# Flamingo-style pair of gated layers on eight cores: LayerNorm sums taken with the residual adds, 16-bit turns of the quantised codes, a fourth FFN tile, and new orders for loads and engines

## The chip, the cores and the metric

The kernel runs on the 8 cores of one Trainium2 chip. Every core has 4 of the 32 batches of 128 tokens and a copy of all weights; the cores exchange nothing. The metric is the device time in microseconds of the slowest core, over several runs. Each core has a TensorE (PE, matmuls), a VectorE (DVE), a ScalarE (ACT), a GpSimd (POOL) and a SyncE (SP), which only issues transfers; 16 DMA engines move the data.

## The reference, cut to what matters

Four residual steps, each with a gate `tanh(g)` and each on a LayerNorm of `x` (mean and variance over 1024 features, epsilon 1e-5):

```
x = x + tanh(g_xattn[0]) * softmax(ln(x) @ ctx.T) @ ctx
x = x + tanh(g_ffn[0])   * 2 * sum_h (8*softmax(ln(x)@Wr.T + br))[h] * (ln(x) @ A[h].T) @ B[h].T
x = x + tanh(g_xattn[1]) * softmax((ln(x)@Wq.T + bq) @ (ctx@Wk.T + bk).T / 32) @ ctx
x = x + tanh(g_ffn[1])   * int8_ffn(ln(x))
```

In the last step the activations are quantised for every token: `q = round(xs / scale)`, with `scale = max|xs| / 127`, once for the gate product, once for the up product (each with its own smoothing row `inv_gate`, `inv_up`), and once more for the product behind the SiLU (`inv_inter`), where 512 features go down to 1024. Shapes on a core: x 4 x 128 x 1024, ctx 4 x 128 x 1024, Wq and Wk 1024 x 1024, the FFN weights 1024 x 512 twice and 512 x 1024.

## The kernel before, in words

**Tiling.** A batch of 128 tokens is one tile: tokens on the partitions, 1024 features along them. Steps carry the batch number b = 0 to 3. Products that need the features on the partitions get their operand turned by TensorE (128x128 blocks against an identity) and copied from PSUM by ScalarE.

**The long product.** The query side of the second attention is folded into the key side: for each block of 128 features the kernel computes `kT` (chunks 0 to 7, weights Wk, all 512 tokens) and then `gT = Wq.T @ kT` (chunks 8 to 23, weights Wq, 256 tokens a chunk, so the 8 Wq blocks are loaded twice). Each of the 24 chunks is 0.5 MB of weights. To keep the precision every operand is split in a high and a low part: ScalarE copies the chunk to `w_hi` (L438), VectorE subtracts and gives `w_lo` (L742), and TensorE does three products (L563, L564, L565) for each of 8 feature blocks. In the tables of orders `project.N` is one such block: `project.8` to `project.15` are chunk 1. Three buffers `w_raw` hold chunks on their way: SyncE issues chunk i when `w_lo` of chunk i-3 has been made (L291).

**Everything else between.** Steps of attention 0 (`turn1`, `scores0`, `turn_probs0`, `pv0`), of the LoRA-like layer (`turn2`, `low`, `route`, `turn_low`, `lora`) and of attention 1 (`turn3`, `scores1`, `turn_probs1`, `pv1`) stand between the blocks of the long product, and the FFN of batch 0 too. After the last block come the second attention of batches 2 and 3 and the FFN of batches 1 to 3; this end of the program is called the tail here.

**What sets the order.** `SCHEDULE` holds, by hand or by a planner, one string of steps for each engine, and each engine runs its string in order; semaphores join them. A step has work on several engines under the same name: `weights.9` is ScalarE's L438 and VectorE's L742 for chunk 9. SyncE has no string; its transfers are written out in code (L303 to L340).

**LayerNorm.** For norms 1 to 3 VectorE runs two `bn_stats` (L789), one `bn_aggr` (L791) and adds epsilon (L792); GpSimd takes the power -0.5 (L356); VectorE normalises (L797). For norm 4 the sum of x comes with the residual add (L881, with an accumulated sum) and ScalarE squares the deviations with an accumulated sum (L489).

**FFN.** VectorE and GpSimd make the two smoothed copies (L921, L384), VectorE finds the scales (L912), ScalarE multiplies and adds `1.5 * 2**23`, which rounds (L494, L498), TensorE turns the codes as f32 in two halves (L571), ScalarE copies them as bf16 (L504), and two products of 8 blocks follow (L700). The two code tensors of a batch are turned into the same two PSUM banks, one after the other. SiLU and the second quantisation are on VectorE, GpSimd and ScalarE (L933 to L942, L389, L393, L514); then the turn, the copy (L518), the down product (L720), the scaling (L953) and the residual add (GpSimd L400, for the last batch VectorE L959). There are three FFN tiles; batch 3 uses batch 0's again (`REUSED`).

**Loads.** Small constants and the row `ii_bc` (inv_inter, one row of 512 copied to 128 partitions) come near the start under one semaphore: `small` (L423, ScalarE) waits for all four of these transfers. Five more such rows (`inv_gate`, `inv_up`, `s_wgate`, `s_wup`, `s_wdown`; 2 MB as they land) are issued one after the other in the middle (L330). The FFN weights are converted to bf16 on their way by transfers from GpSimd's queue (L370, L371, L375).

## Time and profile before

| | us |
|---|---|
| time, median of 3 runs | 219.8 (218.78 to 220.86) |
| span of the slowest core in the profiled execution | 222.5 |
| span of the fastest core in it | 209.4 |
| TensorE busy in the slowest core | 180.5 (81%) |
| VectorE busy | 151.5 (68%) |
| ScalarE busy | 95.5 (43%) |
| GpSimd busy | 55.5 (25%) |

The page shows no time of the profiled execution besides its span from first to last instruction, 222.5 us, which is 2.7 us over the median of the runs. Engines' busy times overlap. A matmul's duration in the trace is from its start to its modelled end, and matmuls overlap: how fast they go shows in the distance between starts. The granted clock is given as a share of 2.4 GHz.

### The profile page before, as it was taken

The page shows a single profiled execution, that of the slowest core. Times are in us where ns is not written, and L with a number is a line of the kernel's source. Part 1 is how long each engine was busy: PE and PEld are TensorE (multiplying, and loading weights), DVE is VectorE, ACT ScalarE, POOL GpSimd, SP SyncE. Part 2 cuts the span into 40 slices and gives each one's busy share as a digit, 9 for nine tenths or more (in the row PEclk, how much of TensorE's full clock was granted, in tenths as well). Part 3 has the DMA queues.
Part 4 walks back from the last instruction along what each step waited for, and adds up shares of the span by engine and source line. Part 5 has one row for each costly group of instructions (what it writes and reads, how often), then busy time and mean ns, then how long its engine had stood idle before and what let it go on. Part 6 is the DMA issues. An engine that isn't in the chain of part 4 may idle for free.

```text
span 222.5 us, 2969 instructions; the slowest of 8 cores (209.4 to 222.5 us)
## 1 busy us (share of the span) xinstructions
PE 180.5 (81%) x1132; PEld 151.7 (68%) x1132; DVE 151.5 (68%) x277; ACT 95.5 (43%) x169; POOL 55.5 (25%) x48
## 2 busy tenths in 40 slices
PE   0496389999999899999999980079999987888871
PEld 0375278888887689899999970079996975444430
DVE  0675069378889768687584730098967986999875
ACT  2660067531345335435434300244575537678430
POOL 1001024400304100423020020014003520887491
PEclk9999859999999999999999996559999999999998
DMA  5997979360203120234898999973200000020025
GB/s 118 299 320 208 248 241 306 123 269 1 94 3 115 75 81 25 94 99 133 121 230 179 275 129 195 245 179 101 94 3 0 0 3 0 1 94 0 4 95 189
DMA packets 12447, 27.77 MB, mean 125 GB/s; under 512 B 1680, under 2 KB 4752, under 8 KB 12432
## 3 DMA queue, kind: packets, MB, share of 16 engines
q1 hardware_dynamic: 9824, 24.43, 35.5%
q0 software_dynamic: 2608, 3.15, 10.5%
q8 instruction: 9, 0.15, 0.3%
q14 instruction: 6, 0.05, 0.1%
HBM read 28.62 MB, written 2.10 MB: 138 GB/s over the span
## 4 chain that ended last, share of the span: by engine, by line
PE 34%; DVE 24%; DMA 20%; ACT 7%; issue 6%; SPq 5%; POOL 2%; DVEq 0%; POOLq 0%; ACTq 0%
DMA w_raw<-in_w_chunks_dram 13%; DMA ii_bc<-in_inv_inter_dram 7%; DVE w_parts L742 6%; PE kg L563 6%; PE kg L564 6%; PE kg L565 6%; PE single L589 3%; PE double L571 3%; ACT w_parts L438 3%; DVE sm L912 3%; DVE stats L789 2%; SPq L304 2%; DVE xn L797 2%; DVE ffn_tiles L909 2%; DVE ffn_tiles L921 2%
## 5 line engine op out<-in xcount | busy, mean ns | idle before, releaser
L563 PE MATMUL kg<-kT_parts,w_parts 128*128 128x256 f32 x128 | 38.6, 302 | 13.7 <-DVE w_parts L742 13.7
L742 DVE TENSOR_TENSOR w_parts<-w_raw,w_parts 128x1024 fp32r<-128x1024 f32 x23 | 31.2, 1358 | 25.9 <-ACT w_parts L438 25.8
L356 POOL TENSOR_TENSOR rstd<-var_eps,minus_half 128x1 f32<-128x1 f32 x16 | 11.8, 739 | 122.6 <-DVE var_eps L792 97.2
L564 PE MATMUL kg<-kT_parts,w_parts 128*128 128x256 f32 x128 | 36.5, 285 | 0.0
L565 PE MATMUL kg<-kT_parts,w_parts 128*128 128x256 f32 x128 | 36.5, 285 | 0.0
L563 PEld LDWEIGHTS kg<-kT_parts,w_parts 128*128 128x128 f32 x128 | 24.8, 194 | 14.5 <-DVE w_parts L742 14.1
L563 PE MATMUL kg<-ctxT_parts,w_parts 128*128 128x512 f32 x64 | 27.3, 426 | 8.7 <-DVE ctxT_parts L753 8.7
L438 ACT ACTIVATE w_parts<-w_raw 128x1024 fp32r<-128x1024 f32 x23 | 24.3, 1057 | 16.8 <-DMA w_raw<-in_w_chunks_dram 16.8
L564 PE MATMUL kg<-ctxT_parts,w_parts 128*128 128x512 f32 x64 | 25.9, 404 | 0.0
L565 PE MATMUL kg<-ctxT_parts,w_parts 128*128 128x512 f32 x64 | 25.8, 402 | 0.0
L564 PEld LDWEIGHTS kg<-kT_parts,w_parts 128*128 128x128 f32 x128 | 24.8, 194 | 0.3
L565 PEld LDWEIGHTS kg<-kT_parts,w_parts 128*128 128x128 f32 x128 | 24.8, 194 | 0.0
L563 PEld LDWEIGHTS kg<-ctxT_parts,w_parts 128*128 128x128 f32 x64 | 12.5, 196 | 12.0 <-issue 8.7
L362 POOL TENSOR_TENSOR ctx_parts<-ctx_raw,ctx_parts 128x1024 fp32r<-128x1024 f32 x4 | 10.8, 2691 | 26.4 <-ACT ctx_parts L431 26.4
L789 DVE BATCH_NORM_STATS2 stats<-xs 128x6 f32<-128x512 f32 x24 | 15.4, 682 | 1.7 <-DMA xs<-in_x_dram 1.6
L460 ACT ACTIVATE xT<-double 128x512 f32<-128x512 f32 x16 | 8.7, 594 | 15.5 <-PE double L571 15.5
L565 PEld LDWEIGHTS kg<-ctxT_parts,w_parts 128*128 128x128 f32 x64 | 12.6, 197 | 2.8
L453 ACT ACTIVATE gT<-kg 128x256 f32<-128x256 f32 x16 | 6.2, 385 | 18.9 <-PE kg L565 18.9
L564 PEld LDWEIGHTS kg<-ctxT_parts,w_parts 128*128 128x128 f32 x64 | 12.6, 197 | 2.1
L589 PE MATMUL single<-ctxT_raw,xT 128*128 128x128 f32 x64 | 9.6, 314 | 4.5 <-ACT xT L460 4.5
L589 PEld LDWEIGHTS single<-ctxT_raw,xT 128*128 128x128 f32 x64 | 9.2, 226 | 5.1 <-ACT xT L460 4.9
L797 DVE TENSOR_SCALAR xn<-xs,mv,rstd 128x1024 f32<-128x1024 f32 x12 | 11.5, 961 | 1.6 <-POOL rstd L356 1.6
(151 smaller groups left out, 356.4 us busy)
## 6 DMA issues: line engine op xcount, KB each, us to landing
w_raw<-in_w_chunks_dram SPq DMA_DIRECT2D x23, 512.0 KB, 5.6
ctxT_raw<-in_ctx_T_dram SPq DMA_DIRECT2D x8, 256.0 KB, 8.3
xs<-in_x_dram SPq DMA_DIRECT2D x4, 512.0 KB, 9.8
ctx_raw<-in_ctx_dram SPq DMA_DIRECT2D x4, 512.0 KB, 9.5
out_dram<-xs SPq DMA_DIRECT2D x8, 256.0 KB, 2.0
...
```

The costliest lines, as they stand in the source:

```text
L356: nc.gpsimd.tensor_tensor(rstd[:, b, n:n + 1], var_eps[:, b, n:n + 1], minus_half[:, :], ALU.pow).then_inc(ln_rstd[n].sem, 1)
L362: nc.gpsimd.tensor_tensor(ctx_parts[b][:, 1, :], ctx_raw[:, b % 2, :], ctx_parts[b][:, 0, :].bitcast(F32), ALU.subtract).then_inc(ctx_lo_d ...
L438: nc.scalar.activation(w_hi[:, i % 2, :, :].rearrange("p k m -> p (k m)"), w_raw[:, i % RAW, :], ACT.Copy).then_inc(w_hi_done.sem, 1)
L460: nc.scalar.activation(xT[:, b % 2, 4 * h:4 * h + 4, :].rearrange("p k t -> p (k t)"), banks(b, h), ACT.Copy).then_inc(copied[name].sem, 1)
L563: nc.tensor.matmul(bank, w_hi[:, i % 2, k, :], of_hi, start=(k == 0), stop=False)
L564: nc.tensor.matmul(bank, w_hi[:, i % 2, k, :], of_lo, start=False, stop=False)
L565: ins = nc.tensor.matmul(bank, w_lo[:, i % 2, k, :], of_hi, start=False, stop=(k == KD - 1))
L571: ins = nc.tensor.transpose(bank[:, k * P:(k + 1) * P], src[:, (4 * h + k) * P:(4 * h + k + 1) * P], ident[:, :])
L589: ins = nc.tensor.matmul(single[b % 2][:, 0:P], xT[:, b % 2, k, :], ctxT_raw[:, k, b * P:(b + 1) * P], start=(k == 0), stop=(k == KD - 1))
L742: nc.vector.tensor_tensor(w_lo[:, i % 2, :, :].rearrange("p k m -> p (k m)"), w_raw[:, i % RAW, :], w_hi[:, i % 2, :, :].rearrange("p k m ...
L789: ins = nc.vector.bn_stats(stats[:, b, n, 6 * h:6 * h + 6], xs[:, b, h * HALF:(h + 1) * HALF])
L797: nc.vector.tensor_scalar(dst, xs[:, b, :], mv[:, b, n, 0:1], rstd[:, b, n:n + 1], ALU.subtract, ALU.mult).then_inc(ready.sem, 1)
```

## The change

- **Norms 2 and 3** are done as norm 4 was: the residual adds x1, x2, x3 (now L893, L922, L940) all leave the sum of x; VectorE makes `neg_mean` (L855); ScalarE squares the deviations with a sum (L525, step names `mean2`, `mean3`, `mean4` in its string); VectorE makes variance plus epsilon (L861). Only norm 1 keeps `bn_stats`. All squares write one scrap buffer, so each waits for the one before.
- **Turns as 16-bit words.** `2**14` more is added in rounding, so that the low 16 bits of each f32 word hold the code with an offset. TensorE turns every second bf16 word (`[:, 0::2]`) against a bf16 identity, 8 blocks into one bank, and ScalarE reads the bank as int16, 1024 wide in one instruction (L540) instead of two of 512. Gate and up codes now have a bank each and don't wait for each other. GpSimd makes the bf16 identity at the start.
- **Fourth FFN tile.** Batch 3 gets a tile of its own where `w_raw` and `w_parts` lie (free when the long product is over).
- **Loads as steps.** SyncE has a string too. Every row has a semaphore of its own and is waited for only where it is used; `small` waits for 3 transfers and no longer for `ii_bc`; the three FFN weight loads are separate GpSimd steps with their own semaphores.
- **New orders** for all engines.

The number of chunks and their products are the same (`SHARED` is 0).

The core of the diff:

```diff
-        ffn_tiles = sb("ffn_tiles", [P, 2, 4 * D])
+        kT_room = sb("kT_room", [P, 2, 4 * D])
+        w_room = sb("w_room", [P, 7 * D])
+        ffn = [kT_room[:, 0, :], ctx_room[:, :], kT_room[:, 1, :], w_room[:, 0:4 * D]]
+        codes_bits_g, codes_bits_u, inter_bits = ([t.bitcast(BF16)[:, 0::2] for t in ts] for ts in (codes_g, codes_u, xs_i))
...
-            for dst, src in ((gates[:, 0:2], g_xattn), (gates[:, 2:4], g_ffn), (br_bc[:, :], router_b), (ii_bc[:, :], inv_inter)):
-                sp.dma_start(dst, src.partition_broadcast(P)).then_inc(small_loaded, 16)
+            def load_small(_):
+                for dst, src in ((gates[:, 0:2], g_xattn), (gates[:, 2:4], g_ffn), (br_bc[:, :], router_b)):
+                    sp.dma_start(dst, src.partition_broadcast(P)).then_inc(small_loaded, 16)
...
-                    nc.gpsimd.dma_start(wuT[:, :, :], w_up_T.rearrange("(k p) i -> p k i", p=P)).then_inc(ffn_loaded, 16)
-                    nc.gpsimd.dma_start(wdT[:, :, :], w_down_T.rearrange("(k p) d -> p k d", p=P)).then_inc(ffn_loaded, 16)
+                    nc.gpsimd.dma_start(wuT[:, :, :], w_up_T.rearrange("(k p) i -> p k i", p=P)).then_inc(wu_loaded, 16)
+                elif n == 1:
+                    nc.gpsimd.dma_start(wgT, w_gate_T.rearrange("(k p) i -> p k i", p=P)).then_inc(wg_loaded, 16)
+                else:
+                    nc.gpsimd.dma_start(wdT[:, :, :], w_down_T.rearrange("(k p) d -> p k d", p=P)).then_inc(wd_loaded, 16)
...
+            def squares(n):
+                def square(b):
+                    act.wait_ge(mean_done[n].sem, mean_done[n].at(b))
+                    if last_squares:
+                        act.wait_ge(last_squares[0].sem, last_squares[0].at(last_squares[1]))
+                    last_squares[:] = [squares_done[n], b]
+                    nc.scalar.activation(deviations[:, :], xs[:, b, :], ACT.Square, bias=neg_mean[:, b, n:n + 1],
+                                         accum_out=sq_sum[:, b, n:n + 1]).then_inc(squares_done[n].sem, 1)
...
-                    for h in range(NH):
-                        act.wait_ge(turned[name].sem, turned[name].at(b, h + 1))
-                        nc.scalar.activation(dst[b][:, 4 * h:4 * h + 4, :].rearrange("p k t -> p (k t)"), ffn_bank[b][h],
-                                             ACT.Identity, bias=-ROUND).then_inc(copied[name].sem, 1)
+                    act.wait_ge(turned[name].sem, turned[name].at(b))
+                    nc.scalar.activation(dst[b].rearrange("p k t -> p (k t)"), ffn_bank[b][h].bitcast(I16), ACT.Identity,
+                                         bias=-BIAS16).then_inc(copied[name].sem, 1)
...
+            def turn_bits(src, n, bank, ev):
+                out16 = bank.bitcast(BF16)
+                for k in range(n):
+                    ins = nc.tensor.transpose(out16[:, k * P:(k + 1) * P], src[:, k * P:(k + 1) * P], ident16[:, :])
+                ins.then_inc(ev.sem, 1)
...
-                nc.vector.tensor_tensor(xs[:, b, :], double[b % 2][:, :, :].rearrange("p h n -> p (h n)"), xs[:, b, :],
-                                        ALU.add).then_inc(x2_done.sem, 1)
+                nc.vector.scalar_tensor_tensor(xs[:, b, :], double[b % 2][:, :, :].rearrange("p h n -> p (h n)"), 1.0, xs[:, b, :],
+                                               ALU.mult, ALU.add, accum_out=x_sum[:, b, 2:3]).then_inc(x2_done.sem, 1)
```

SyncE's new string, the one new table:

```
first.0 ctxT.0 x.0 first.1 ctxT.1-6 w.1 ctxT.7 w.2 x.1 bias.0 small.0 ii.0 ctx.0 x.2 ctx.1 w.3 x.3 w.4-5 ctx.2 down.0
up.0 w.6-9 ctx.3 w.10-13 row.0 w.14-17 row.1-2 w.18-19 row.3 w.20 row.4 w.21-23 store.0-7
```

How instructions move, at the three places that the prediction speaks of. First, SyncE's queue from the second tiles of x on, before (`w_raw` is a chunk; the five rows of L330 stand together):

```order
L321 DMA xs<-in_x_dram 128x1024 x2
L297 DMA ctx_raw<-in_ctx_dram 128x1024 x2
L291 DMA w_raw<-in_w_chunks_dram 128x1024 x13
L330 DMA ctxT_raw<-in_inv_gate_dram 128x1024
L330 DMA ctxT_raw<-in_inv_up_dram 128x1024
L330 DMA ctxT_raw<-in_s_wgate_dram 128x512
L330 DMA ctxT_raw<-in_s_wup_dram 128x512
L330 DMA ctxT_raw<-in_s_wdown_dram 128x1024
L291 DMA w_raw<-in_w_chunks_dram 128x1024 x6
L340 DMA out_dram<-xs 128x512 x8
```

After, the same stretch of SyncE's queue:

```order
L317 DMA w_raw<-in_w_chunks_dram 128x1024 x4
L323 DMA ctx_raw<-in_ctx_dram 128x1024
L317 DMA w_raw<-in_w_chunks_dram 128x1024 x4
L356 DMA ctxT_raw<-in_inv_gate_dram 128x1024
L317 DMA w_raw<-in_w_chunks_dram 128x1024 x4
L356 DMA ctxT_raw<-in_inv_up_dram 128x1024
L356 DMA ctxT_raw<-in_s_wgate_dram 128x512
L317 DMA w_raw<-in_w_chunks_dram 128x1024 x2
L356 DMA ctxT_raw<-in_s_wup_dram 128x512
L317 DMA w_raw<-in_w_chunks_dram 128x1024
L356 DMA ctxT_raw<-in_s_wdown_dram 128x1024
L317 DMA w_raw<-in_w_chunks_dram 128x1024 x3
```

The five rows, L330 before and L356 now, are spread over seven chunk loads: the first stands behind chunk 13 and the last ahead of chunk 21, where all five stood between chunks 17 and 18.

Second, GpSimd's queue about the FFN weight loads, before:

```order
L362 TENSOR_TENSOR ctx_parts<-ctx_raw,ctx_parts 128x1024
L356 TENSOR_TENSOR rstd<-var_eps,minus_half 128x1
L362 TENSOR_TENSOR ctx_parts<-ctx_raw,ctx_parts 128x1024
L356 TENSOR_TENSOR rstd<-var_eps,minus_half 128x1 x2
L370 DMA wuT<-in_w_up_T_dram 128x8x512
L371 DMA wdT<-in_w_down_T_dram 128x4x1024
L356 TENSOR_TENSOR rstd<-var_eps,minus_half 128x1 x2
L375 DMA ctx_raw<-in_w_gate_T_dram 128x8x512
L356 TENSOR_TENSOR rstd<-var_eps,minus_half 128x1 x2
```

After:

```order
L392 TENSOR_TENSOR ctx_parts<-ctx_raw,ctx_parts 128x1024
L386 TENSOR_TENSOR rstd<-var_eps,minus_half 128x1 x2
L399 DMA wuT<-in_w_up_T_dram 128x8x512
L392 TENSOR_TENSOR ctx_parts<-ctx_raw,ctx_parts 128x1024
L386 TENSOR_TENSOR rstd<-var_eps,minus_half 128x1 x3
L405 DMA wdT<-in_w_down_T_dram 128x4x1024
L386 TENSOR_TENSOR rstd<-var_eps,minus_half 128x1 x3
L403 DMA ctx_raw<-in_w_gate_T_dram 128x8x512
L386 TENSOR_TENSOR rstd<-var_eps,minus_half 128x1
L412 TENSOR_TENSOR kT_room<-kT_room,ctxT_raw 128x1024
```

`wuT` moves ahead of the last split of ctx, `wdT` (the down weights) is parted from it by four instructions, and `ctx_raw<-in_w_gate_T` (the gate weights) still comes last.

Third, ScalarE at the start, before (L423 is `small`, L460 the copy of the first turned x, L449 the first kT, L438 chunk preparation):

```order
L416 ACTIVATE w_parts<-w_raw 128x512
L419 ACTIVATE ctxT_parts<-ctxT_raw 128x512
L416 ACTIVATE w_parts<-w_raw 128x512
L419 ACTIVATE ctxT_parts<-ctxT_raw 128x512 x2
L438 ACTIVATE w_parts<-w_raw 128x1024
L419 ACTIVATE ctxT_parts<-ctxT_raw 128x512 x5
L423 ACTIVATE gates<-gates 128x4
L460 ACTIVATE xT<-double 128x512 x2
L449 ACTIVATE kT_parts<-kg,bk_col 128x2x256
L438 ACTIVATE w_parts<-w_raw 128x1024
L431 ACTIVATE ctx_parts<-ctx_raw 128x1024
```

After:

```order
L446 ACTIVATE w_parts<-w_raw 128x512
L449 ACTIVATE ctxT_parts<-ctxT_raw 128x512
L446 ACTIVATE w_parts<-w_raw 128x512
L449 ACTIVATE ctxT_parts<-ctxT_raw 128x512 x5
L490 ACTIVATE xT<-double 128x512 x2
L449 ACTIVATE ctxT_parts<-ctxT_raw 128x512
L468 ACTIVATE w_parts<-w_raw 128x1024
L449 ACTIVATE ctxT_parts<-ctxT_raw 128x512
L497 ACTIVATE probs,sm<-single,sm 128x128
L479 ACTIVATE kT_parts<-kg,bk_col 128x2x256
L453 ACTIVATE gates<-gates 128x4
L468 ACTIVATE w_parts<-w_raw 128x1024
```

`small` (L453 now) moves behind the first copy of turned x, the first softmax and the first kT, and stands just ahead of `w_hi` of chunk 2. VectorE in the same place, before (L789 to L792 and L797 are norm 1 of batch 0, L753 the splits of ctx):

```order
L750 TENSOR_TENSOR w_parts<-w_raw,w_parts 128x512
L753 TENSOR_TENSOR ctxT_parts<-ctxT_raw,ctxT_parts 128x512
L750 TENSOR_TENSOR w_parts<-w_raw,w_parts 128x512
L753 TENSOR_TENSOR ctxT_parts<-ctxT_raw,ctxT_parts 128x512 x2
L742 TENSOR_TENSOR w_parts<-w_raw,w_parts 128x1024
L753 TENSOR_TENSOR ctxT_parts<-ctxT_raw,ctxT_parts 128x512 x4
L789 BN_STATS stats<-xs 128x6 x2
L791 BN_AGGR mv<-stats 128x2
L792 TENSOR_SCALAR var_eps<-mv 128x1
L753 TENSOR_TENSOR ctxT_parts<-ctxT_raw,ctxT_parts 128x512
L797 TENSOR_SCALAR xn<-xs,mv,rstd 128x1024
```

After:

```order
L806 TENSOR_TENSOR w_parts<-w_raw,w_parts 128x512
L809 TENSOR_TENSOR ctxT_parts<-ctxT_raw,ctxT_parts 128x512
L846 BN_STATS stats<-xs 128x6 x2
L848 BN_AGGR mv<-stats 128x2
L849 TENSOR_SCALAR neg_mean<-mv 128x1
L850 TENSOR_SCALAR var_eps<-mv 128x1
L868 TENSOR_SCALAR xn<-xs,neg_mean,rstd 128x1024
L806 TENSOR_TENSOR w_parts<-w_raw,w_parts 128x512
L809 TENSOR_TENSOR ctxT_parts<-ctxT_raw,ctxT_parts 128x512 x7
L798 TENSOR_TENSOR w_parts<-w_raw,w_parts 128x1024
```

Norm 1 of batch 0 stood behind seven of the eight splits of ctx, and its L797 behind all; now (L846 to L868) it stands behind the first alone.

## Rows read from the trace of the kernel before

**Rows 1.** Spans and clock of the cores.
```profile
core 1: 222.5 us, clock 0.950
...
core 4: 209.4 us, clock 0.982
```

**Rows 2.** Stretches of core 1 (start:end, length, then busy us of each engine).
```profile
core 1: us, PE busy (x) PEld busy (x) DVE busy (x) ACT busy (x) POOL busy (x), PEclk, DMA share, GB/s
8.60:20.00 11.40, 10.57 (x36) 7.65 (x36) 8.11 (x13) 5.40 (x8) 0.69 (x1) 1.00 0.93 277
20.00:30.00 10.00, 4.42 (x23) 3.70 (x24) 1.46 (x5) 2.00 (x5) 0.17 (x1) 0.82 0.88 242
30.00:70.00 40.00, 40.00 (x213) 34.48 (x213) 31.70 (x60) 17.79 (x32) 9.54 (x7) 0.96 0.42 143
75.00:130.00 55.00, 54.66 (x411) 51.93 (x410) 39.67 (x71) 22.55 (x46) 9.62 (x9) 1.00 0.57 129
...
132.50:145.80 13.30, 0.00 (x0) 0.00 (x0) 1.20 (x2) 1.54 (x3) 0.00 (x0) 0.62 1.06 217
...
169.50:220.10 50.60, 41.21 (x249) 26.91 (x247) 44.87 (x88) 26.76 (x46) 29.04 (x20) 1.00 0.10 36
...
0.00:40.00 40.00, 25.00 (x105) 20.05 (x106) 19.72 (x33) 17.59 (x28) 6.84 (x11) 0.91 0.83 244
```

**Rows 3.** Waits of TensorE in core 1, the longest, and core 4's two.
```profile
PE kg L563 <- DVE w_parts L742: 13.7, 2, 13.4
...
PE single L589 <- ACT xT L460: 4.5, 1, 4.5
...
PE kg L563 <- DVE w_parts L742: 7.8, 2, 7.2
```

**Rows 4.** SyncE's issues about the rows (start us, us, what).
```profile
111.21 0.67 SPq L330 DMA_DIRECT2D ctxT_raw<-in_inv_gate_dram  x1
...
115.05 41.24 SPq L291 DMA_DIRECT2D w_raw<-in_w_chunks_dram  x6
```

**Rows 5.** Chunk loads issued at 98:102, 108:111, 116:121: us to landing.
```profile
w_raw<-in_w_chunks_dram SPq DMA_DIRECT2D x1, 512.0 KB, 6.2
...
w_raw<-in_w_chunks_dram SPq DMA_DIRECT2D x1, 512.0 KB, 11.5
...
w_raw<-in_w_chunks_dram SPq DMA_DIRECT2D x1, 512.0 KB, 25.7
```

**Rows 6.** ScalarE waits for the constants; TensorE at two clocks: timeline.
```profile
28.00 0.20 ACT L423 ACTIVATE gates<-gates 128x4 f32<-128x4 f32 x1 [12.15 <-DMA ii_bc<-in_inv_inter_dram]
...
28.74 3.78 PE L589 MATMUL single<-ctxT_raw,xT 128*128 128x128 f32 x16 [4.50 <-ACT xT L460]
...
45.39 1.95 PE L589 MATMUL single<-ctxT_raw,xT 128*128 128x128 f32 x16
...
147.97 1.65 PE L571 MATMUL single<-ident,xn 128*128 128x128 f32 x8
...
156.14 1.04 PE L571 MATMUL single<-ident,xn 128*128 128x128 f32 x8
```

**Rows 7.** Groups by line: norm statistics, squares, residual add with a sum.
```profile
L789 DVE BATCH_NORM_STATS2 stats<-xs 128x6 f32<-128x512 f32 x24 | 15.4, 682 | 1.7 <-DMA xs<-in_x_dram 1.6
...
L489 ACT ACTIVATE deviations<-xs,sm 128x1024 bf16<-128x1024 f32 x4 | 4.6, 1147 | 3.6 <-DVE sm L890 3.6
...
L881 DVE SCALAR_TENSOR_TENSOR xs<-double,sm,xs 128x1024 f32<-128x1024 f32 x3 | 3.8, 1279 | 0.5 <-PE double L603 0.5
```

**Rows 8.** VectorE in the tail: a norm beside a GpSimd operation, timeline.
```profile
173.24 2.65 DVE L797 TENSOR_SCALAR xn<-xs,mv,rstd 128x1024 f32<-128x1024 f32 x1
```

**Rows 9.** TensorE: two products of a Wq chunk, timeline; one 512 wide, chain.
```profile
155.78 0.28 PE L563 MATMUL kg<-kT_parts,w_parts 128*128 128x256 f32 x1
155.90 0.28 PE L564 MATMUL kg<-kT_parts,w_parts 128*128 128x256 f32 x1
...
35.20 0.23 PE kg L564
```

347 lines of the change are left out of this document (183 added, 164 removed).

## The prediction

> **What bounds the kernel now.** I first looked at the cores side by side. They do the same work, and yet core 1 needs 222.5 us and core 4 only 209.4 [rows 1]. Something that isn't computation costs up to 13 us. Then I read what TensorE waits for [rows 3]: 13.4 us in one piece for `w_lo` of a chunk in core 1, 7.2 in core 4, and 4.5 near the start for the first copy of turned x. The table of stretches [rows 2] then gives three regimes. From 30 to 70 us TensorE is busy 40.00 of 40.00, from 75 to 130 it is busy 54.66 of 55: there it is the bound, and VectorE (31.7 of 40, 39.7 of 55) has room. From 132.5 to 145.8 it does nothing, with the 16 DMA engines full (share 1.06). From 169.5 to 220.1, the tail, VectorE is busy 44.87 of 50.6 and TensorE 41.21: VectorE's queue is the bound, and it has only 5.7 us of gaps.
>
> The long hole comes from the order of transfers. SyncE issues the five rows from 111.21 on and the next chunk at 115.05, behind them [rows 4], while two FFN weight loads from GpSimd's queue are under way. A chunk takes 6.2 us to land alone, 11.5 beside the FFN weights, and 25.7 behind the rows as well [rows 5]. It is chunk 18 that comes too late; chunks are issued three ahead, which covers less than that.
>
> At the start, `small` on ScalarE waits 12.15 us for `ii_bc`, a row that isn't needed before the tail [rows 6]. Behind it in the queue stands the copy of turned x that TensorE waits for.
>
> **The change part by part**, summed against core 1's span of 222.5.
>
> *Rows and FFN weights apart: -15.0, +2.* The wait of 13.4 goes [rows 3]. So does the slow clock behind it: the granted clock is at 1.2 GHz after the hole, and eight turns take 1.65 us where they take 1.04 at 2.4 [rows 6]. That is 0.6, and nine products beside them lose about 1 more, an estimate: they advance at the same ratio. Together 15.0. What is late next? A Wq chunk is 24 products 0.12 us apart [rows 9], 2.9 us; 16 of them are 46 us, and the steps that the new string puts between them (two `low`, three `scores`, two `lora`, four `pv`, ten turns) some 25 more, an estimate from their groups: 4.4 us a chunk. A chunk load is issued three chunks ahead, so it has 11 us until ScalarE wants it and some 14 until TensorE does. Beside FFN loads it needs 11.5 [rows 5]; with one 0.5 MB row ahead of it, an estimate of 3 to 4 us more, from 0.5 MB at half of the 244 GB/s of the start [rows 2]. By the new order the first row should meet the end of `wuT`, rows two to four nothing, and the gate weights only the last two or three chunks. So most loads come in time, and one or two are late by a microsecond. The bounds are 0 and 13.4, the whole wait given back in pieces; I take 2, near the low end, because the cover is about as long as the row of 11.5.
>
> Here the Trainium skill has a rule that speaks against the change: "DMA: Bandwidth & Descriptors", section "SWDGE vs HWDGE vs iDMA", says that transfers from GpSimd and from SyncE feed different queues of the same DMA engines, which serve them in turn, so a chunk beside an FFN load gets about half. The trace agrees: 6.2 becomes 11.5 [rows 5]. By the rule alone three FFN loads at three times slow more chunks than two together did, which would make it 214. That is the second rival below.
>
> *The start: -8.2, +4.* Between 8.6 and 30 us TensorE is idle 0.8 + 5.6 = 6.4 us [rows 2], and the scores after the wait go at the low clock: 3.78 us where the next batch's take 1.95, so 1.8 [rows 6]. Together 8.2. What comes in its place: VectorE now does norm 1 of batch 0 ahead of seven splits of ctx. Two `bn_stats` are 1.4 us [rows 7]; with the small ones, GpSimd's power and the norm I estimate 3.4. And x, 0.5 MB, is fetched ahead of the ctx pieces, which is 2 us at 244 GB/s, beside the 3.4 and not on top. The splits then pace chunk 0, while before TensorE took chunk 1 between. I take 3 of 3.4. Then `down` and `up`, the LoRA weights, are now issued behind a wait for ctx 0; 9.3 and 9.8 MB (of 1.05 million bytes) stand up to their ends, so at 244 GB/s [rows 2] they land at 40 and 42 us, just where `low.0` and ScalarE's `split_up` want them: 1 us, between 0 and 4. `small` itself waits for transfers with 4.5 MB ahead of them, as before, which is 19 to 20 us at that rate, and TensorE has chunk 1 to do until about 25: nothing.
>
> *Norm sums: 0.* VectorE loses 16 `bn_stats` of 0.68, 10.9 us [rows 7], and the aggregations, and gets small operations back; x2 now costs the 1.28 of x3 [rows 7]. ScalarE gets 8 squares of 1.15, 9.2 us [rows 7], and their reads of the sum. All of it lies in the stretch where TensorE is full [rows 2], which hides it, so it gains nothing; none of it lies in the tail, where VectorE is the bound, since norm 4 worked like this already. If a square stands ahead of a chunk's `w_hi` and the chunk is late by it, it costs up to 1.3 us each; the reserve of three chunks takes that. Bounds: -2 and +10; I take 0.
>
> *16-bit turns: -0.4.* Eighty f32 turns advance at about 0.11 us (a group of 8 takes 1.04, its last one ending late) [rows 6]. No row shows a bf16 turn: between no gain and half. Some 16 lie inside TensorE's stretch, 0.9 us at most; the others lie in the tail, beside VectorE. The copy of 1024 words replaces two of 512: no change. I take 0.4, between 0 and 0.9.
>
> *Tail: -2.7.* One norm (norm 3 of batch 3, 2.65 us beside a GpSimd operation [rows 8]) moves out of the tail into the covered stretch. The gaps of 5.7 us stay: batch 0's gate product now comes after the long product, which opens two gaps of 1 to 2 us, and independent banks and the fourth tile close others. The fourth tile by itself gives nothing: VectorE was never waiting for the old one in the tail. Bounds for the tail: 0 and -7 (norm and most gaps).
>
> Sum: 222.5 - 15.0 + 2 - 8.2 + 4 - 0.4 - 2.7 = 202.2 us of span. The profiled execution lies 2.7 over the median of the runs. Part of that is the waiting that now goes, so I take off half, 1.2: **201.0 us**, 8.6% less than 219.8.
>
> As a cross-check: core 4, with half of the stall, is at 209.4; without its 7.2 and the slow clock behind it (1.6 again) it would be at 200.6 [rows 1, 3].
>
> **Rivals.**
>
> *Start at the low clock (207).* TensorE now gets its blocks of chunk 0 one by one. If these gaps keep the clock at 1.2 GHz, the scores' rows give a factor of 2 [rows 6]: the first 12 blocks, of 0.68 us (three products of 0.23 [rows 9]), cost 8 us more; about 2 of that the start pays already, an estimate: +6. For it: the clock fell to 0.82 on average in 20:30 with short waits [rows 2]. Against: in 8.6:20 the record has it at full [rows 2] while ctx pieces trickled in too. The Trainium skill, "TensorE: Matmul & The Clock Gate", section "HAM oscillation", warns of matmul bursts between DMA waits that restart at half rate each time; in this trace only the two long waits did that [rows 2, 6].
>
> *The stall comes back in pieces (214).* The bytes are the same, and cover is thin. If every late chunk costs and the 13.4 all return: 201 + 13 = 214. Against: from 75 to 130 us the DMA share is 0.57 [rows 2], so there is room in time.
>
> *Slower: ScalarE's queue (223).* The squares wait for x, and `w_hi` of a chunk stands behind them in the same queue. If all eight put a chunk late by the add, the mean and the square, 1.28 + 1.15 [rows 7] and some 0.4 for the small operations, 2.8 us each, 22 us come on top: 223. It decides from 2.3 us lost at each of eight. Against: chunks are prepared two ahead.
>
> *Tail tighter (193).* If the new order closes VectorE's 5.7 us of gaps and the mid waits vanish too: 201 - 8.
>
> **How the numbers follow.** Forecast 0.62 (own range 196 to 206), low clock 0.14, stall in pieces 0.12, tighter tail 0.08, slower 0.04. Range 194 to 212: it takes in the first two, most of the third and the upper part of the fourth. About 1% can be told from no change here; within 1% and slower come only from the tails of the last two: faster by over 1% 0.94, within 1% 0.02, slower 0.04.
>
> **What would show it.** In the profile after: no wait of TensorE for `w_lo` above 3 us; chunk loads that never need over 16 us; no wait of ScalarE for `ii_bc`; the cores' spans within 6 us instead of 13; VectorE busy near 140 us and ScalarE near 105; a tail from the last `w_lo` to the last add of 47 to 50 us with VectorE still the fuller engine; TensorE busy 165 to 173. It is wrong if TensorE idles over 5 us in the middle, if the low clock lasts beyond 16 us at the start, or if the tail falls below 45.

## The result, and the profile after

The changed kernel takes 199.96 us (median of 4 runs, 199.25 to 200.99), the kernel before beside it on the same chip 220.33 (218.78 to 221.51). The ratio is 0.9081, with a 95% interval of 0.9021 to 0.9140: 9.2% faster. Comparisons here leave out executions in which one die ran slower, at a lower clock than the other, or that took over 1.5% more than the kernel's fastest.

The cores of the profiled execution, with their spans and granted clocks:

```profile
core 5: 195.0 us, clock 0.991
core 6: 197.8 us, clock 0.991
```

These are the fastest and the slowest: they lie 2.8 us apart, where they lay 13.1 apart [rows 1]. By the page TensorE is busy 172.8 us, 87% of the span of core 6:

```profile
PE 172.8 (87%) x1128; PEld 145.3 (73%) x1132; DVE 133.9 (68%) x269; ACT 103.8 (52%) x177; POOL 53.6 (27%) x49
```

Next the stretches of core 6, in the columns of [rows 2]:

```profile
8.60:20.00 11.40, 7.64 (x31) 6.08 (x30) 8.10 (x15) 6.85 (x11) 0.55 (x1) 1.00 0.87 282
20.00:30.00 10.00, 10.00 (x53) 8.48 (x52) 6.86 (x18) 3.98 (x8) 0.55 (x1) 1.00 0.98 336
30.00:70.00 40.00, 40.00 (x224) 34.43 (x223) 25.48 (x52) 20.84 (x37) 10.00 (x7) 1.00 0.41 126
75.00:130.00 55.00, 54.64 (x423) 52.40 (x422) 33.47 (x67) 30.34 (x58) 7.90 (x10) 1.00 0.77 188
130.00:145.00 15.00, 15.00 (x128) 14.54 (x127) 12.18 (x21) 9.17 (x17) 5.15 (x4) 1.00 0.67 118
146.30:195.10 48.80, 38.67 (x245) 23.38 (x247) 41.65 (x85) 26.92 (x39) 28.37 (x19) 0.97 0.10 37
```

The hole of 13.3 us is gone: from 20 to 145 us TensorE hardly rests. The DMA share from 75 to 130 us has gone from 0.57 to 0.77, and from 1.06 to 0.67 where the hole was [rows 2]. VectorE has lost 6 us of work both in 30:70 and in 75:130; ScalarE took some of it. In the start's first row TensorE has only 7.64 of 11.4, where it had 10.57; in the second it has all 10, where it had 4.42.

TensorE's longest waits in core 6 (total, times, longest):

```profile
PE kg L606 <- DVE ctxT_parts L809: 8.0, 1, 8.0
PE double L614 <- DVE xn L868: 3.8, 1, 3.8
PE kg L646 <- DVE probsT_lo L883: 2.1, 1, 2.1
```

There is no wait for `w_lo` among them [rows 3]. The first is the start, until the first block of ctx is ready. The second has grown: it is the turn of batch 0's x, which now stands behind one block of the long product (1.6 to 3.8 us in the eight cores). When the loads were issued, on GpSimd and on SyncE, core 6:

```profile
78.35 1.09 POOL L399 DMA_DIRECT2D wuT<-in_w_up_T_dram  x1 [16.54 <-PE kg L608]
...
95.22 0.82 POOL L405 DMA_DIRECT2D wdT<-in_w_down_T_dram  x1
...
129.91 0.92 POOL L403 DMA_DIRECT2D ctx_raw<-in_w_gate_T_dram  x1
```

```profile
87.75 0.43 SPq L356 DMA_DIRECT2D ctxT_raw<-in_inv_gate_dram  x1
...
119.49 0.43 SPq L356 DMA_DIRECT2D ctxT_raw<-in_s_wdown_dram  x1
```

The lines of `wuT` and `wdT` are the ones to keep in mind. In core 1 before, they were issued at 104.3 and 105.4:

```profile
104.28 1.08 POOL L370 DMA_DIRECT2D wuT<-in_w_up_T_dram  x1
105.35 0.76 POOL L371 DMA_DIRECT2D wdT<-in_w_down_T_dram  x1
```

That is, the change parts them, and also has them issued 26 and 10 us earlier.

### The profile page after: what moved, and what is told of

Read it like the earlier page. It is cut to its first block, busy times and chain, and to the rows that moved or that the text cites. A ratio compares the mean times of both kernels' runs of the same rounds, so it can differ in the third digit from the quotient of the medians.

```text
span 197.8 us, 2981 instructions; the slowest of 8 cores (195.0 to 197.8 us)
## 1 busy us (share of the span) xinstructions
PE 172.8 (87%) x1128; PEld 145.3 (73%) x1132; DVE 133.9 (68%) x269; ACT 103.8 (52%) x177; POOL 53.6 (27%) x49
## 4 chain that ended last, share of the span: by engine, by line
PE 69%; DVE 13%; DMA 10%; ACT 5%; issue 1%; POOL 1%; SPq 0%; DVEq 0%; ACTq 0%; POOLq 0%
PE kg L606 14%; PE kg L607 13%; PE kg L608 13%; DMA w_raw<-in_w_chunks_dram 6%; DMA xs<-in_x_dram 4%; PE double L614 3%; PE single L667 3%; PE double L708 3%; PE single L634 3%; PE double L750 3%; DVE sm L960 3%; PE single L614 2%; PE double L776 1%; PE double L646 1%; PE double L648 1%; PE double L647 1%
## 5 line engine op out<-in xcount | busy, mean ns | idle before, releaser
L798 DVE TENSOR_TENSOR w_parts<-w_raw,w_parts 128x1024 fp32r<-128x1024 f32 x23 | 28.1, 1221 | 15.4 <-ACT w_parts L468 15.4
L606 PE MATMUL kg<-kT_parts,w_parts 128*128 128x256 f32 x128 | 37.8, 295 | 0.0
L608 PE MATMUL kg<-kT_parts,w_parts 128*128 128x256 f32 x128 | 36.2, 283 | 0.0
L607 PE MATMUL kg<-kT_parts,w_parts 128*128 128x256 f32 x128 | 36.2, 283 | 0.0
L386 POOL TENSOR_TENSOR rstd<-var_eps,minus_half 128x1 f32<-128x1 f32 x16 | 9.5, 597 | 87.6 <-DVE var_eps L861 61.7
L606 PEld LDWEIGHTS kg<-kT_parts,w_parts 128*128 128x128 f32 x128 | 24.6, 192 | 0.5 <-DVE w_parts L798 0.2
L607 PEld LDWEIGHTS kg<-kT_parts,w_parts 128*128 128x128 f32 x128 | 24.5, 191 | 0.2
L608 PEld LDWEIGHTS kg<-kT_parts,w_parts 128*128 128x128 f32 x128 | 24.4, 191 | 0.0
L525 ACT ACTIVATE deviations<-xs,neg_mean 128x1024 bf16<-128x1024 f32 x12 | 13.8, 1152 | 4.6 <-DVE neg_mean L855 4.1
L392 POOL TENSOR_TENSOR ctx_parts<-ctx_raw,ctx_parts 128x1024 fp32r<-128x1024 f32 x4 | 9.9, 2470 | 14.6 <-ACT ctx_parts L461 14.6
L868 DVE TENSOR_SCALAR xn<-xs,neg_mean,rstd 128x1024 f32<-128x1024 f32 x12 | 10.2, 848 | 3.9 <-POOL rstd L386 3.6
L614 PE MATMUL double<-ident,xn 128*128 128x128 f32 x64 | 9.3, 293 | 3.8 <-DVE xn L868 3.8
L614 PEld LDWEIGHTS double<-ident,xn 128*128 128x128 f32 x64 | 8.0, 151 | 5.0 <-DVE xn L868 4.5
L479 ACT ACTIVATE kT_parts<-kg,bk_col 128x512 fp32r<-128x512 f32 x8 | 5.4, 681 | 6.9 <-PE kg L608 6.9
## 6 DMA issues: line engine op xcount, KB each, us to landing
wuT<-in_w_up_T_dram POOLq DMA_DIRECT2D x1, 1024.0 KB, 15.1
```

The lines of the kernel that those rows point to most:

```text
L386: nc.gpsimd.tensor_tensor(rstd[:, b, n:n + 1], var_eps[:, b, n:n + 1], minus_half[:, :], ALU.pow).then_inc(ln_rstd[n].sem, 1)
L392: nc.gpsimd.tensor_tensor(ctx_parts[b][:, 1, :], ctx_raw[:, b % 2, :], ctx_parts[b][:, 0, :].bitcast(F32), ALU.subtract).then_inc(ctx_lo_d ...
L525: nc.scalar.activation(deviations[:, :], xs[:, b, :], ACT.Square, bias=neg_mean[:, b, n:n + 1], accum_out=sq_sum[:, b, n:n + 1]).then_inc( ...
L606: nc.tensor.matmul(bank, w_hi[:, i % 2, k, :], of_hi, start=(k == 0), stop=False)
L607: nc.tensor.matmul(bank, w_hi[:, i % 2, k, :], of_lo, start=False, stop=False)
L608: ins = nc.tensor.matmul(bank, w_lo[:, i % 2, k, :], of_hi, start=False, stop=(k == KD - 1))
```

## The experiments

Each was timed beside the kernel before on its chip, so ratios are what is compared. The times are medians. The last three columns are means over the eight cores of the profiled execution: when the last `w_lo` starts (that of chunk 23), what follows from there, and the span. From one execution to another this mean span varies: between 212.6 and 216.2 us for the kernel before, between 211.8 and 214.7 for a_rows_ffn, within 1.7 us for every other kernel.

| kernel | ratio to before | us | last w_lo | rest | span |
|---|---|---|---|---|---|
| before | 1 | 220.3 | 161.7 | 54.4 | 216.2 |
| b_small | 0.9949 | 219.3 | 159.2 | 54.3 | 213.5 |
| b_rows | 0.9863 | 217.7 | 154.8 | 54.3 | 209.2 |
| b_loads | 0.9873 | 218.2 | 155.6 | 54.4 | 209.9 |
| b_ffn | 0.9461 | 208.2 | 149.7 | 54.4 | 204.1 |
| b_all | 0.9452 | 207.7 | 148.1 | 54.4 | 202.5 |
| a_bn | 0.9387 | 207.2 | 150.9 | 52.9 | 203.8 |
| a_turns2 | 0.9192 | 202.8 | 143.8 | 55.0 | 198.9 |
| a_tile3 | 0.9223 | 203.9 | 143.9 | 55.5 | 199.5 |
| a_xlate | none | 205.6 | 149.2 | 53.1 | 202.3 |
| a_xlate2 | 0.9312 | 205.3 | 147.8 | 52.9 | 200.6 |
| a_rows | 0.9212 | 202.9 | 145.8 | 52.6 | 198.4 |
| a_rows_ffn | 0.9939 | 218.6 | 161.9 | 52.8 | 214.7 |
| after | 0.9081 | 200.0 | 143.8 | 52.9 | 196.7 |

**b_small: the inverse scale on its own semaphore, in the kernel before.**

```
-            for dst, src in (..., (br_bc[:, :], router_b), (ii_bc[:, :], inv_inter)):
+            for dst, src in (..., (br_bc[:, :], router_b)):
+            sp.dma_start(ii_bc[:, :], inv_inter.partition_broadcast(P)).then_inc(ii_loaded, 16)
-                act.wait_ge(small_loaded, 16 * 4)
+                act.wait_ge(small_loaded, 16 * 3)
```

> The kernel before, with the inverse scale of the inner activations (ii_bc) on a semaphore of its own, which GpSimd awaits at batch 0's smoothing; ScalarE's gates await three small loads instead of four. Nothing else differs. Theory (the start's stall is this load): the 12 us wait of ScalarE ends, TensorE goes on with its first projections, and the time falls by 6 to 9 us, to about 212 to 214 us; the middle's stall of some 14 us stays as it is. Rival (the wait at the start covers one for w_lo or ctxT that is nearly as late): the gain is under 3 us, and another wait of the same length stands in its place.

Ratio 0.9949, interval 0.9865 to 1.0032: no change that can be told. The theory named the wait rightly: none for `ii_bc` is left on ScalarE (`small` waits 5.2 to 8.4 us for another of its rows, `br_bc`), and up to 30 us TensorE is busy 20.2 us in the mean of the cores instead of 17.9. But from 30 to 50 us it is busy 18.4 instead of 20.0. ScalarE, then TensorE, in core 3:

```profile
31.71 1.06 ACT L430 ACTIVATE bT_hi<-ffn_tiles 128x1024 fp32r<-128x1024 f32 x1 [4.12 <-DMA ffn_tiles<-in_lora_up_dram]
32.67 1.04 ACT L441 ACTIVATE w_parts<-w_raw 128x1024 fp32r<-128x1024 f32 x1
...
35.03 0.50 PE L566 MATMUL kg<-ctxT_parts,w_parts 128*128 128x512 f32 x1 [1.31 <-DVE w_parts L745]
```

ScalarE now comes sooner to the copy of the LoRA up weights and waits 3.6 to 5.3 us for their load (2.3 at most before); `w_hi` of a chunk stands behind it in the queue. So 1.6 of the 2.3 us are gone again by 50 us: as the rival had it, another wait stands in the place of the first. In the middle the longest wait for `w_lo` is 8.6 us in the mean of the cores, where it was 9.8, but in core 3 it is 13.5 instead of 7.8:

```profile
PE kg L566 <- DVE w_parts L745: 13.5, 1, 13.5
```

The expected 6 to 9 us were wrong.

**b_rows: the five rows one by one behind chunks 13, 17, 17, 19 and 20, in the kernel before.**

```
+            behind = {13: (0,), 17: (1, 2), 19: (3,), 20: (4,)}
+            for i in range(5, CHUNKS):
+                load_chunk(i)
+                for n in behind.get(i, ()):
```

> The kernel before, with the five broadcast rows of SyncE issued one by one behind chunks 13, 17, 17, 19 and 20 instead of all five in a row after chunk 17; the GpSimd loads of the FFN matrices stay where they are, together. Nothing else differs. Theory (the middle's stall is transfers that land late because the rows and the FFN matrices share the queues with the weight chunks): TensorE's waits of 13.7 and 4.5 us for w_lo shrink to under 6 us together, and the time falls by 8 to 12 us, to 208 to 212 us; some is left since the FFN matrices are still issued together. Rival (the stall is the order of the work or VectorE's load, not the loads): less than 3 us goes, 217 us or more.

Ratio 0.9863 (0.9548 to 1.0178), no gain that can be told, and the cores run from 199.8 to 215.5 us. In core 2 the wait for `w_lo` has gone, in cores 0, 5 and 6 there are still 7 to 8 us in one piece; the longest was 6.1 to 13.4 before. The time lies in the rival's range, but its ground doesn't hold: loads are part of the stall, for the mean span is 209.2 and 210.5 us in the two executions, where it was 212.6 to 216.2. But the time is that of the slowest cores: core 5 keeps 8.1 us in one piece, and core 3 has 5.0 us in two and a poor start (TensorE busy 15.1 of the first 30 us).

**b_loads: both of these.**

> Both edits on the kernel before: the inverse scale out of the gates' wait, and the five rows one by one. Orders on the engines, norm sums, turns and tiles are as before. Theory (nearly the whole gain of the change is its loads): 199 to 204 us, at most 4 us from the changed kernel. Rival (the new orders, the norm sums on TensorE and ScalarE or the tail carry a good part): 206 us or more.

Ratio 0.9873 (0.9699 to 1.0047). That falls in the rival's range, and the theory that row and scale loads are nearly the whole gain is dead. The trace says why. In core 7 the DMA engines were full from 110 to 140 us:

```profile
110.00:120.00 10.00, 10.00 (x79) 9.61 (x78) 6.50 (x15) 4.70 (x11) 1.47 (x1) 1.00 1.07 216
120.00:130.00 10.00, 9.67 (x74) 9.08 (x72) 5.25 (x12) 1.35 (x6) 1.43 (x2) 1.00 1.02 197
130.00:140.00 10.00, 5.40 (x32) 5.20 (x32) 3.98 (x7) 2.16 (x3) 0.56 (x1) 0.83 1.01 209
```

The three FFN weight loads (3.1 MB), four of the rows (1.6 MB) and the chunks are issued from 101 us on and all want to move there. Moving the rows alone doesn't empty it.

**b_ffn: wuT ahead of the last split of ctx, wdT behind it, in the kernel before.**

```
-... ctx.2 stats3.0 ctx.3 stats2.2 stats2.3 project.68
+... ctx.2 stats3.0 project.68 ctx.3 project.76 stats2.2 stats2.3
```

> The kernel before, with the FFN weight loads on GpSimd apart: wuT ahead of the last split of ctx (issued near 80 us instead of 104), wdT behind it (near 92 us). The five rows stay together behind chunk 17, and the inverse scale stays in the gates' wait. The edits to the rows alone (1.4% faster) and to rows and inverse scale (1.3%) took away less than half of what was expected of them, and TensorE still waits 5 to 9 us there with the DMA engines full from 104 to 140 us: 1 MB each of wuT, wdT and the gate weights and 2 MB of rows share that stretch with the chunks. Theory (FFN weights issued 25 us earlier, in the stretch where the DMA engines are half idle, are the greater part of the middle's gain): TensorE's wait for w_lo in the middle falls under 4 us in all cores, and the time to 205 to 210 us. Rival (it is the rows): 215 us or more.

208.2 us, ratio 0.9461 (0.9373 to 0.9550), as the theory had it: no wait for `w_lo` in the middle is above 0.9 us in any core. GpSimd's queue and the stretch of the old stall, in core 3:

```profile
78.06 1.08 POOL L370 DMA_DIRECT2D wuT<-in_w_up_T_dram  x1 [1.64 <-PE kg L566]
...
88.53 0.79 POOL L372 DMA_DIRECT2D wdT<-in_w_down_T_dram  x1
```

```profile
130.00:145.00 15.00, 14.30 (x118) 13.88 (x117) 12.65 (x23) 8.64 (x16) 3.64 (x2) 1.00 0.71 158
```

TensorE is busy 14.3 of 15 there, with the five rows still together. Two steps moved in one queue are worth 5.4%.

**b_all: all three edits of loads.**

> The kernel before, with all three edits of loads: inverse scale out of the gates' wait, the five rows one by one, wuT and wdT early and apart. Norm sums, turns, tiles and the engines' other orders are as before. Theory (all of the middle's and the start's gain is loads, and the rest is the 3 us of the tail): 202 to 206 us, no wait of TensorE for w_lo in the middle above 2 us, cores within 5 us of each other. Rival (order and norm sums carry a part in the middle too): a wait above 3 us for w_lo stays, and the time is 208 us or more.

207.7 us, ratio 0.9452 (0.9391 to 0.9514): the rows and the inverse scale add nothing that can be told to the FFN loads. The time lies just outside the theory's 202 to 206 us and below the rival's 208. No wait for `w_lo` in the middle is above 1.2 us, and the cores lie within 5.2 us. TensorE still waits 1.2 to 1.4 us for `low_s` between 50 and 75 us, as before the change and in no core after it. So all the loads are worth some 12 us, and 8 us of the change are something else.

**a_rows and a_rows_ffn: the same from the other side, in the changed kernel.**

```
-up.0 w.6-9 ctx.3 w.10-13 row.0 w.14-17 row.1-2 w.18-19 row.3 w.20 row.4 w.21-23 store.0-7
+up.0 w.6-9 ctx.3 w.10-17 row.0-4 w.18-23 store.0-7
```

and in a_rows_ffn also, on GpSimd:

```
-... var1.3 load_ffn.0 ctx.3 var2.2 var3.0-1 load_ffn.2 var3.2 var2.3 var3.3
+... var1.3 ctx.3 var2.2 var3.0-1 var3.2 var2.3 load_ffn.0 load_ffn.2 var3.3
```

> The changed kernel, with the five rows together again behind chunk 17 in SyncE's list; the FFN matrices stay apart from one another on GpSimd. Theory (it is rows and FFN matrices together that crowd the queues): chunk loads issued near the rows land in 10 to 14 us instead of 5 to 8, there is slack for that, and the time is 200 to 203 us with TensorE waiting up to 3 us for w_lo in the middle. Rival (the rows alone are the stall): a wait of 8 us or more for w_lo comes back, and the time is 207 us or more.

> The changed kernel, with the five rows together behind chunk 17, and wuT and wdT together on GpSimd behind the power of norm 2 of batch 3, as the kernel before had both; with the rows alone together it took 203.6 us. Theory (rows together only hurt beside late FFN weights): the wait for w_lo in the middle comes back with 5 to 12 us, and the time is 208 to 214 us. Rival (the new orders keep TensorE fed whatever the loads do): under 205 us.

Rows together: 0.9212 (0.9029 to 0.9396), an interval that holds the changed kernel's ratio; at most a few us. There is a small loss in the trace: in five of the eight cores TensorE waits 1.2 to 3.2 us for `probs` in the middle. FFN weights late as well: 218.6 us, 0.9939 (0.9894 to 0.9984). Nearly all of the change's gain is gone, and more than the theory gave. The long wait, on TensorE and on ScalarE, core 3:

```profile
138.55 0.47 PE L714 MATMUL double<-ident,probs 128*128 128x128 f32 x1 [15.87 <-ACT probs L497]
```

```profile
135.24 1.06 ACT L468 ACTIVATE w_parts<-w_raw 128x1024 fp32r<-128x1024 f32 x1 [17.00 <-DMA w_raw<-in_w_chunks_dram]
```

How to read the two: TensorE names `probs`, which ends at 138.5, but `probs` itself stands in ScalarE's queue behind a `w_hi` that waited 17.0 us for its chunk, and waits for VectorE, where `w_lo` of the same chunk stands ahead. The name on TensorE's row is only the last link.

**a_bn: norms 2 and 3 by bn_stats again, in the changed kernel.** The means and variances are the same; the eight squares of these norms on ScalarE are left out.

```
+                    if n < 3:
+                        for h in range(NH):
+                            ins = nc.vector.bn_stats(stats[:, b, 6 * h:6 * h + 6], xs[:, b, h * HALF:(h + 1) * HALF])
+                        link(ins)
+                        link(nc.vector.bn_aggr(mv[:, b, :], stats[:, b, :]))
```

> The changed kernel, with the mean and variance of norms 2 and 3 taken by two bn_stats and one bn_aggr on VectorE, in the place of the mean from the add's sum, and without the 8 squares of these norms on ScalarE. VectorE gets some 11 us more, ScalarE 9 us less, all before 150 us. Theory of the prediction (all of it lies beside a full TensorE): 199 to 201 us. Rival (w_lo and the codes of a turn then come late by VectorE's queue; TensorE lost 1.2 us between 50 and 75 us in the kernel before by such a wait, 25.00 of 25 busy here): 202 to 205 us, with waits of TensorE for low_s, xn or w_lo in the middle.

207.2 us, ratio 0.9387 (0.9330 to 0.9444): against the changed kernel's 0.9081 some 6.7 us are lost (0.0306 of 220), 7.1 by the mean spans, all of it ahead of the last `w_lo`. VectorE in core 5, then TensorE:

```profile
100.01 1.23 DVE L934 SCALAR_TENSOR_TENSOR xs<-double,xs 128x1024 f32<-128x1024 f32 x1 [1.04 <-PE double L685]
...
101.28 1.29 DVE L859 BATCH_NORM_STATS2 stats<-xs 128x6 f32<-128x512 f32 x2
...
102.97 1.28 DVE L905 SCALAR_TENSOR_TENSOR xs<-double,sm,xs 128x1024 f32<-128x1024 f32 x1
...
104.29 1.29 DVE L859 BATCH_NORM_STATS2 stats<-xs 128x6 f32<-128x512 f32 x2
...
105.99 2.35 DVE L800 TENSOR_TENSOR w_parts<-w_raw,w_parts 128x1024 fp32r<-128x1024 f32 x2
```

```profile
107.26 0.39 PE L608 MATMUL kg<-kT_parts,w_parts 128*128 128x256 f32 x1 [3.13 <-DVE w_parts L800]
```

Two residual adds fall together, each now with its statistics, and `w_lo` comes 6.0 us after the first of them began. In the changed kernel the same stretch is 2.7 us:

```profile
95.88 1.23 DVE L922 SCALAR_TENSOR_TENSOR xs<-double,xs 128x1024 f32<-128x1024 f32 x1 [1.04 <-PE double L683]
...
98.61 1.22 DVE L798 TENSOR_TENSOR w_parts<-w_raw,w_parts 128x1024 fp32r<-128x1024 f32 x1
```

Both are of core 5. The rival holds. With two shorter waits, 0.7 us for `xn` and 1.1 for `probs`, TensorE is idle 4.9 us longer from 75 to 130 us. The granted clock falls as well after the wait of 3.1, in six of the eight cores, lowest in core 0:

```profile
104.00:108.00 4.00, 4.00 (x19) 4.00 (x20) 1.70 (x2) 0.00 (x0) 0.25 (x1) 0.50 0.65 222
```

VectorE isn't full (33.1 of 45 us from 30 to 75, 36.8 of 55 from 75 to 130), but what counts is what stands in a row ahead of `w_lo`. A reservation: these orders were written for the sums; in the old order (b_all) the same statistics cause no wait for `w_lo` above 1.4 us, so 7 us is what they cost in this order, not in every one.

**a_turns2: each turn of 16-bit words twice.** The output is the same.

```
-                for k in range(n):
+                for k in [*range(n), *range(n)]:
```

> The changed kernel, with each of the 80 turns of a 16-bit block (qx, the gates' and ups' codes, the inner ones) done twice into the same place, so that TensorE spends on them what f32 blocks cost (0.054 us a block twice, against 0.109 us); the output is the same. The kernel before with all three edits of loads leaves 0.945 of the time before, the changed kernel 0.908: some 8 us are not loads, and TensorE is busy 177.8 us there and 173.1 here (mean over the cores). Theory of the prediction (turns are worth 0.4 us, 0.9 at most, since most of them lie beside VectorE in the tail): 200.5 to 201 us. Rival (they stand in the chain of the tail and are worth most of 4.4 us): 202.5 to 204.5 us.

202.8 us, ratio 0.9192 (0.9125 to 0.9258); 2.2 us by the mean spans (198.5 to 199.1 in the five executions, against 196.4 to 196.9 in the four of the changed kernel). The last `w_lo` starts at the same time, so it is all in the tail. VectorE's gaps there, in core 6, the doubled kernel first and the changed one second:

```profile
153.56 0.75 DVE L982 SCALAR_TENSOR_TENSOR kT_room<-double,sm,ctxT_raw 128x512 f32<-128x512 f32 x1 [3.13 <-PE double L750]
```

```profile
152.21 0.75 DVE L982 SCALAR_TENSOR_TENSOR kT_room<-double,sm,ctxT_raw 128x512 f32<-128x512 f32 x1 [2.24 <-PE double L750]
```

The first gap is 0.9 us longer, and three of 0.40 to 0.75 us open at later scalings that had none. Doing eight turns once more costs 0.43 us, and it shows wherever VectorE waits for a chain of turn, copy and product. The time lies in the rival's range, near its lower end. The run doubles TensorE's part alone: what the one wide copy and the bank of its own for each code tensor are worth isn't tested.

**a_tile3: batch 3's FFN tile in batch 0's place again.**

```
-        ffn = [kT_room[:, 0, :], ctx_room[:, :], kT_room[:, 1, :], w_room[:, 0:4 * D]]
+        ffn = [kT_room[:, 0, :], ctx_room[:, :], kT_room[:, 1, :], kT_room[:, 0, :]]
```

> The changed kernel, with batch 3's FFN tile in the place of batch 0's again, as before, instead of where the weight chunks lie; batch 3's norm 4, codes and scaling wait for batch 0's last users of the tile, and on GpSimd, VectorE, ScalarE and TensorE the few steps about it stand in an order without a circle. Theory (VectorE never waits for the tile; the fourth tile is worth nothing): 200 to 201 us. Rival (the tile opens one of the two gaps of 1 to 2 us in the tail): 202 us or more.

203.9 us, ratio 0.9223 (0.9152 to 0.9294); 2.8 us by the mean spans, all in the tail. On GpSimd batch 3's codes now stand behind batch 0's last adds, and start at 175.64 instead of 169.81; both lines below are of this kernel, core 6, the second from VectorE further on:

```profile
175.64 2.14 POOL L414 TENSOR_TENSOR kT_room<-kT_room,ctxT_raw 128x1024 f32<-128x1024 bf16 x1
```

```profile
186.06 0.75 DVE L988 SCALAR_TENSOR_TENSOR kT_room<-double,sm,ctxT_raw 128x512 f32<-128x512 f32 x1 [2.12 <-PE double L752]
```

In the changed kernel the scaling that answers to it starts at 181.89 without a gap. The rival holds. How much is the tile and how much the order that it forces wasn't parted.

**a_xlate and a_xlate2: x of batch 0, its norm and its turn behind the eight pieces of ctx.** The first:

```
-first.0 ctxT.0 x.0 first.1 ctxT.1-6 w.1 ctxT.7 w.2
+first.0 ctxT.0 first.1 ctxT.1-6 w.1 ctxT.7 x.0 w.2
-ctxT.0 stats1.0 norm1.0 ctxT.1-7 weights.1 scores0.0
+ctxT.0-7 weights.1 stats1.0 norm1.0 scores0.0
-project.0 turn1.0 project.1-5 scores0.0 project.6-11 turn_probs0.0 project.12-19
+project.0-11 turn1.0 project.12-13 scores0.0 project.14-15 turn_probs0.0 project.16-19
```

The second also has `weights.2` ahead of batch 0's first scores on ScalarE and VectorE.

> The changed kernel, with x of batch 0, its norm 1 and its turn behind the eight ctx pieces again, on SyncE, VectorE, ScalarE and TensorE. Theory (x ahead of ctx costs TensorE about 3 us of products at the start): the wait of 3 to 4 us behind the first product goes, and the time falls by 2 to 3 us against the changed kernel, to 197 to 198 us. Rival (chunk 1 or x is then late instead, and the idle time only moves): 199 to 202 us, with a wait of 2 us or more for the turned x or for w_lo between 15 and 30 us.

> The kernel with x of batch 0 behind the ctx pieces (205.6 us), with chunk 2's two halves put ahead of batch 0's first scores on ScalarE and VectorE. There TensorE's idle time up to the first turn fell from 11.8 to 8.6 us, but VectorE then waited 4.4 us for the first scores with w_lo of chunk 2 behind them in its queue, TensorE lost 2.8 us for it, and the clock fell. Theory (the 3 us are to be had if nothing stands behind the scores): no wait for w_lo above 1 us before 35 us, 197 to 198.5 us. Rival (whatever comes late at the start, the scores or a chunk, makes up for it): 200 us or more, with another wait of 2 us or more before 35 us.

For a_xlate there is one time, 205.6 us, and no interval; a_xlate2 takes 205.3 (0.9312, 0.9251 to 0.9373). Both are slower than the changed kernel, so the theory falls twice. The wait after the first product does go, but another comes for each kernel. In a_xlate it is 2.8 us for `w_lo` of chunk 2. In a_xlate2 `w_lo` of chunk 2 is in time, and then the keys and the turn of the second x are late; TensorE, core 6:

```profile
29.27 0.47 PE L606 MATMUL kg<-ctxT_parts,w_parts 128*128 128x512 f32 x1 [1.79 <-DVE kT_parts L839]
34.36 1.09 PE L614 MATMUL double<-ident,xn 128*128 128x128 f32 x8 [2.10 <-DVE xn L868]
```

Batch 0's scores, softmax and gates then come when VectorE also owes keys, norms and `w_lo`; this is read from the orders. x early costs 1.6 to 3.8 us at once, and still TensorE is busy 19.5 of 30 us and then 20.0 of 20 up to 50 us in the mean of the cores, where a_xlate2 has 18.7 and 18.3. As with the norms, the other steps of these orders were written for x early; an order planned for x late wasn't run.

## Why the prediction came out, and which steps failed

The time is 0.5% from the forecast (201.0), and the case that was called likeliest is the one that came. The sum behind it was less good. That the total came so close is luck: large terms missed in opposite directions.

*The long stall: gone, as predicted, but for a reason that was only half named.* The prediction put it to "the order of transfers", rows and FFN weights, and its cure to having them apart. The rows by themselves give no gain that can be told (ratio 0.986, its interval reaching past 1) and the FFN weights 5.4%. The prediction used the DMA share of 0.57 from 75 to 130 us only as a ground against its second rival; that `wuT` moves by 26 us into that room, which turned out to be the cure, it didn't say, though the share and GpSimd's order both stood there. The +2 for chunks that are late by a little didn't come: TensorE has no wait for `w_lo` after 30 us in any core.

One of its readings was off. "6.2 us to land alone" is the load issued at 98 us; in the same core those issued from 66 to 94 us landed in 3.2 to 3.5:

```profile
w_raw<-in_w_chunks_dram SPq DMA_DIRECT2D x1, 512.0 KB, 3.4
```

So a chunk load beside an FFN load took over three times as long as one with nothing large beside it, not twice.

*The second rival* (214 us, the stall in pieces) didn't come. The page "DMA: Bandwidth & Descriptors" of the Trainium skill, section "SWDGE vs HWDGE vs iDMA", has each DMA engine serve the queues of GpSimd's transfers and of SyncE's in turn. The trace agrees in kind, though the slowdown is larger than a half share would give: with `wuT` 15.1 us on its way, chunk loads issued then take up to 11.5 us, where they took 3.4 and 3.6 just before it. From 70 to 150 us the median is 6.0. Slower loads of one chunk at a time are covered; several at once were not.

*The start: -8.2 was mis-sized.* The wait for `ii_bc` had that price in core 1 [rows 6], the worst case of eight. In the mean its cure gives TensorE 2.3 us by 30 us, and 1.6 of them are lost again by 50 us at the next load in ScalarE's queue (b_small). The time shows none of it, neither with the middle's stall nor without it, where b_all is no faster than b_ffn by an amount that can be told. The +1 for the late LoRA weights didn't come in the changed kernel: no core waits there for the up weights, since their copy stands later in ScalarE's string. It was this load that took the gain in b_small.

*x and norm 1 early: +3 had the wrong sign.* Locally it is right: 3.8 us of waiting in the slowest core, where 3.4 were reckoned. But the two kernels with x late are 4 to 6 us slower by the mean spans, in orders that were written for x early.

*Norm sums: 0, bounds -2 and +10, was as large a miss.* Undone, they cost 7 us, in an order that was written for them; what they gave over the old order isn't known. The step took a busy share as cover: TensorE full, VectorE with room. It left out that the statistics stand directly ahead of `w_lo` in VectorE's queue.

*16-bit turns: 0.4 of at most 0.9.* Measured 2.2 us. "Between no gain and half" was right for one turn, which advances every 0.054 us now:

```profile
147.61 0.62 PE L723 MATMUL double<-ident,kT_room 128*128 128x128 bf16 x8
148.04 0.36 PE L606 MATMUL kg<-kT_parts,w_parts 128*128 128x256 f32 x1
```

The bound failed, since it counted only the turns beside a full TensorE and held those of the tail for hidden.

*Tail: -2.7 gave -1.5* (54.4 to 52.9 by the means). From the last `w_lo` to the last add it is 48.8 us, inside the 47 to 50 that were named, and the gate product of batch 0 behind the long one does open two gaps, 2.24 and 1.26 us. "The fourth tile by itself gives nothing" was wrong: 2.8 us with the order that it allows. So the tail gains more by turns and tile than was said, and gives more back; beyond the two gaps the runs don't show where.

*The balance.* The sum put the loads at 20 us (-15.0 + 2 in the middle, -8.2 + 1 at the start) and all the rest at nothing (+3, 0, -0.4, -2.7). Loads are some 12, and the rest is 6 to 8. By the table 4.3 us of the rest lie ahead of the last `w_lo` and 1.5 behind it; from 30 to 130 us TensorE is idle 2.4 us less than in b_all. The parts of that rest aren't additive: undone one by one they cost 7.1, 2.2, 2.8 and 3.9 us, 16 in sum, against the 5.8 between b_all and the changed kernel (202.5 and 196.7). Each order is written for the other parts, and what the new orders give without these parts wasn't run.

Of the signs named in advance, these came: no wait for `w_lo` above 3 us, none for `ii_bc`, cores within 6 us, busy times of ScalarE 103.8 and TensorE 172.8. VectorE has 133.9 us, below the 140 that were named. Chunk loads stay under 16 us only from 23 us on: at the start one in core 3 took 17.3. One sign of failure showed, by a hair: products advance at the slow pace, 0.43 us apart, until 17.3 us in core 6, past the 16 that were the limit, and it cost nothing that could be told.
